# Triple products of an interaction network: two 64-column strips of the array, a shorter second stream, and a regrouped tile

## The edit

The first product is issued as two matmuls, of weight columns 0 to 63 and 64 to 126, whose outputs lie in PSUM partitions 0 to 63 and 64 to 126. The second is issued as two matmuls of 64 and 33 columns (89 and 8 columns of zeros, for which `pairs` has 8 more columns) and streams the 10 fields that are kept, 40 columns. The other PE work of a tile stands in three places: after bank 1, after bank 4 and after the last bank. `y_now` becomes a part of `late`.

```diff
-                    ins = nc.tensor.matmul(
-                        acc_first[n % 2][0:FIRST, FIELDS1 * G * x:FIELDS1 * G * (x + 1)],
-                        pairs[half % 2][:, t, 0:FIRST],
-                        diag[half % 2][:, t, :, :].rearrange("p j g -> p (j g)"), start=True, stop=True)
+                    for lo, hi in ((0, STRIP), (STRIP, FIRST)):
+                        ins = nc.tensor.matmul(
+                            acc_first[n % 2][lo:hi, FIELDS1 * G * x:FIELDS1 * G * (x + 1)],
+                            pairs[half % 2][:, t, lo:hi],
+                            diag[half % 2][:, t, :, :].rearrange("p j g -> p (j g)"), start=True, stop=True)
...
-                    ins = nc.tensor.matmul(
-                        acc_second[n % 2][0:SECOND, SECOND_FIELDS * G * x:SECOND_FIELDS * G * (x + 1)],
-                        pairs[half % 2][:, t, FIRST:COLS],
-                        diag[half % 2][:, t, SECOND_FROM:FIELDS1, :].rearrange("p j g -> p (j g)"),
-                        start=True, stop=True)
+                    for lo, hi in ((0, STRIP), (STRIP, PADDED - FIRST)):
+                        ins = nc.tensor.matmul(
+                            acc_second[n % 2][lo:hi, KEPT * G * x:KEPT * G * (x + 1)],
+                            pairs[half % 2][:, t, FIRST + lo:FIRST + hi],
+                            diag[half % 2][:, t, FIELDS1 - KEPT:FIELDS1, :].rearrange("p j g -> p (j g)"),
+                            start=True, stop=True)
...
             def tile(i, q, look=True):
                 for n in range(BANKS_PER_TILE):
                     triple_banks(i, BANKS_PER_TILE * q + n)
-                    if look and n in (LOOK8_AFTER, LOOK10_AFTER):
-                        look_up(i, q, 2, int(n == LOOK10_AFTER))
-                    if n == CROSS_AFTER:
+                    if n == SUMS_AFTER:
                         sum_cross(i, q - 1)
-                    if n == PAIRS_AFTER:
+                        if look:
+                            look_up(i, q, 2, 0)
                         sum_pairs(i, q - 1)
-                    if n in MLP_AFTER:
-                        mlp_result(i, q - 1, MLP_AFTER[n])
-                sum_triples(i, q, 0, TRIPLES_FIRST)
-                mlp_result(i, q - 1, LATE_RESULT)
-                sum_triples(i, q, TRIPLES_FIRST, FIELDS)
-                mlp_result(i, q - 1, RESULTS - 1)
+                    if n == MIDDLE_AFTER:
+                        for r in MIDDLE_RESULTS:
+                            mlp_result(i, q - 1, r)
+                for r in LAST_RESULTS:
+                    mlp_result(i, q - 1, r)
+                if look:
+                    look_up(i, q, 2, 1)
+                for lo, hi, r in SUMS_BY:
+                    sum_triples(i, q, lo, hi)
+                    mlp_result(i, q - 1, r)
```

More of the change, by code:

```diff
@@ L61 @@
 FIELDS1 = FIELDS + 1
-SECOND_FROM = 4
-SECOND_FIELDS = FIELDS1 - SECOND_FROM
 KEPT = NC + 1
+STRIP = P // 2
+SECOND_STRIP = STRIP // 2 + 1
+PADDED = FIRST + STRIP + SECOND_STRIP
+assert FIRST > STRIP and COLS <= PADDED
 ROW_B = NA * FIELDS
@@ L122, in build @@
         sums = sums_flat[:, :].rearrange("p (j c) -> p j c", c=W)
-        pairs = [sb(f"pairs{i}", [P, HALF, COLS])[:, :, :] for i in range(2)]
+        pairs = [sb(f"pairs{i}", [P, HALF, PADDED])[:, :, :] for i in range(2)]
         diag = [sb(f"diag{i}", [P, HALF, FIELDS1, G])[:, :, :, :] for i in range(2)]
@@ L172, in build @@
         zero_one = sb("zero_one", [P, 2])
-        late = sb("late", [P, max(FIELDS1 * FIRST, 8 * BLOCK)])
+        late = sb("late", [P, max(FIELDS1 * FIRST, 9 * BLOCK)])
         z = late[:, 0:2 * BLOCK].rearrange("p (m n) -> p m n", n=BLOCK)
@@ L189, in build @@
         identity_b = sb("identity_b", [P, P], BF16)
-        y_now = sb("y_now", [1, BLOCK])
+        y_now = late[0:1, 8 * BLOCK:9 * BLOCK]
         row_int = sb("row_int", [P, PER8 + PER10], mybir.dt.int32)
@@ L259, in build @@
         JOBS = WIDE2_FROM + len(wide2_jobs)
-        CROSS_AFTER, PAIRS_AFTER = 1, 2
+        SUMS_AFTER = 1
         FIRST_RESULTS = 4
         EARLY_AFTER = {1: 4, 3: 5, 5: 6}
[L268 to L273, removed]
+        MIDDLE_AFTER, MIDDLE_RESULTS = 4, (0, 1)
+        LAST_RESULTS = (2, 3)
+        SUMS_BY = ((0, 9, 4), (9, 18, 5), (18, FIELDS, 6))
+        EARLY_LOOK8, EARLY_LOOK10 = 6, 2
         IDS_AFTER = 3
@@ L411, in set_ones @@
                     nc.vector.memset(pairs[h][:, :, WITHIN:FIRST], 1.0).then_inc(ones_ready, 1)
-                dve.wait_ge(ones_ready, n + 2)
+                    nc.vector.memset(pairs[h][:, :, COLS:PADDED], 0.0).then_inc(ones_ready, 1)
+                dve.wait_ge(ones_ready, 2 * (n + 2))
             for n in range(2):
@@ L914, in second_tile @@
                     triple_banks(0, BANKS_PER_TILE + n)
-                    if n == LOOK8_AFTER:
+                    if n == EARLY_LOOK10:
                         look_up(0, 2, 0, 1)
@@ L918, in second_tile @@
                         mlp_result(0, 0, EARLY_AFTER[n])
-                    if n == BANKS_PER_TILE - 2:
+                    if n == EARLY_LOOK8:
                         look_up(0, 3, 0, 0)
@@ L1022, in copy_triples @@
                     trip2[0:SECOND, :, tokens].rearrange("p j (t g) -> p t j g", g=G),
-                    acc_second[n % 2][0:SECOND, 0:BANK_STEPS * SECOND_FIELDS * G].rearrange(
-                        "p (t j g) -> p t j g", j=SECOND_FIELDS, g=G)[:, :, SECOND_FIELDS - KEPT:SECOND_FIELDS, :]
-                ).then_inc(triples_copied, 1)
+                    acc_second[n % 2][0:SECOND, 0:BANK_STEPS * KEPT * G].rearrange(
+                        "p (t j g) -> p t j g", j=KEPT, g=G)).then_inc(triples_copied, 1)
             def copy_second_sum(i, q):
@@ L1061, in tile @@
                     copy_triples(i, BANKS_PER_TILE * q + n)
-                    if n == CROSS_AFTER:
+                    if n == SUMS_AFTER:
                         copy_second_sum(i, q - 1)
-                    if n == PAIRS_AFTER:
                         copy_first_sum(i, q - 1)
[L1066 to L1069, removed]
+                    if n == MIDDLE_AFTER:
+                        for r in MIDDLE_RESULTS:
+                            copy_result(i, q - 1, r)
+                for r in range(len(MIDDLE_RESULTS), RESULTS):
+                    copy_result(i, q - 1, r)
             dense_by_feature()
```

## The computation

```python
e = jnp.stack([tbl_0[ids[:, 0]], ..., tbl_25[ids[:, 25]]], axis=1)   # 2048 x 26 x 32
x1 = einsum('bik,bjk,hij->bhk', e, e, W1) + b1[None, :, None]
x2 = einsum('bik,bjk,hij->bhk', x1, e, W2) + b2[None, :, None]
z = jnp.sum(jnp.concatenate([x1, x2], axis=1), axis=-1)               # 2048 x 256
h = jnp.concatenate([z, dense_ctx], axis=1)
h = jnp.maximum(h @ W_top1 + b_top1, 0.0)
h = jnp.maximum(h @ W_top2 + b_top2, 0.0)
y = h @ W_top3
```

## The kernel as it stood

| what | value |
| --- | --- |
| median of three runs | 499.95 us |
| the profiled execution | 499.86 us, span 497.7 us |
| PE busy | 467.3 us (94%) |
| DVE busy | 374.9 us (75%) |
| POOL busy | 332.5 us (67%) |
| ACT busy | 199.3 us (40%) |
| chain that ended last | PE 87%, DVE 9% |
| one tile on PE, from its first bank (246.93 us) to the next tile's (273.95 us) | 27.02 us |

### Profiler output for the unedited kernel

How to read it: one execution, slowest core, us unless ns; L and a number is a source line. 1 busy time by engine, 2 the same in 40 slices (tenths; PEclk the granted TensorE clock), 3 DMA queues, 4 the chain that set the end, 5 groups by cost and what they waited for, 6 DMA issues and landing times.

```text
span 497.7 us, 12855 instructions
## 1 busy us (share of the span) xinstructions
PE 467.3 (94%) x4720; PEld 445.7 (90%) x4720; DVE 374.9 (75%) x1323; ACT 199.3 (40%) x521; POOL 332.5 (67%) x328
## 2 busy tenths in 40 slices
PE   2994888889999999999999999999999999999997
PEld 1553887879999999999999999999999999999995
DVE  5989999689969797886959595968869595849000
ACT  7648523404334252424242433425242424243432
POOL 6878877777777777777777777777777777500000
PEclk9997989999999999999999999999999999999999
DMA  7511020012121202011121111120201112100000
GB/s 262 197 22 44 13 59 15 13 25 51 23 52 18 56 14 58 13 41 32 25 47 23 49 22 50 18 54 12 60 13 31 41 25 47 22 6 12 7 8 0
DMA packets 22043, 19.64 MB, mean 39 GB/s; under 512 B 7080, under 2 KB 18800, under 8 KB 22016
## 3 DMA queue, kind: packets, MB, share of 16 engines
q1 hardware_dynamic: 11776, 14.04, 8.9%
q0 software_dynamic: 10240, 5.26, 7.3%
HBM read 16.23 MB, written 0.01 MB: 33 GB/s over the span
## 4 chain that ended last, share of the span: by engine, by line
PE 87%; DVE 9%; DMA 1%; issue 1%; ACT 1%; SPq 0%; DVEq 0%; ACTq 0%
PE acc_first L783 22%; PE acc_z L809 18%; PE acc_second L792 15%; PE acc_look L708 6%; PE acc_mlp L869 6%; PE acc_z L818 4%; PE acc_mlp L860 4%; PE acc_mlp L861 3%; DVE late L463 3%; PE acc_mlp L875 2%; PE acc_mlp L734 1%; DMA weights<-in_L_rec_W 1%; DVE pairs L634 1%; DVE diag L631 1%; DVE pairs L650 1%; PE acc_z L837 1%
## 5 line engine op out<-in xcount | busy, mean ns | idle before, releaser
L401 POOL DMA_INDIRECT rows<-in_tbl,ids_all x320 | 331.6, 1036 | 99.3 <-issue 97.2
L783 PE MATMUL acc_first<-diag,pairs 128*127 128x108 f32 x1024 | 139.1, 279 | 9.6 <-DVE pairs L650 9.6
L783 PEld LDWEIGHTS acc_first<-diag,pairs 128*127 128x127 f32 x1024 | 124.7, 193 | 13.9 <-DVE pairs L650 8.0
L792 PE MATMUL acc_second<-diag,pairs 128*89 128x92 f32 x1024 | 102.6, 244 | 0.0
L809 PE MATMUL acc_z<-trip,weights 127*128 127x128 f32 x832 | 98.0, 276 | 1.2 <-ACT weights L975 0.8
L1016 ACT COPY trip<-acc_first 127x432 f32<-127x432 f32 x128 | 66.4, 519 | 80.7 <-PE acc_first L783 78.4
L809 PEld LDWEIGHTS acc_z<-trip,weights 127*128 127x128 f32 x832 | 95.3, 192 | 1.5 <-ACT weights L975 1.0
L792 PEld LDWEIGHTS acc_second<-diag,pairs 128*89 128x89 f32 x1024 | 93.7, 159 | 0.0
L631 DVE COPY diag<-raw 32x416 f32<-32x416 f32 x128 | 71.2, 557 | 26.8 <-PE acc_second L792 23.5
L634 DVE TENSOR_TENSOR pairs<-raw 128x288 f32<-128x288 f32 (+8 forms) x288 | 71.3, 321 | 0.0
L650 DVE TENSOR_TENSOR pairs<-raw 128x288 f32<-128x288 f32 x128 | 56.0, 449 | 0.0
(11 more groups left out here) (101 smaller groups left out, 421.4 us busy)
## 6 DMA issues: line engine op xcount, KB each, us to landing
ids_int<-in_ids_small SPq DMA_DIRECT2D x17, 384.0 KB, 3.6
rows<-in_tbl,ids_all POOLq DMA_INDIRECT x320
gram<-trip SPq DMA_DIRECT2D x112, 8.5 KB
trip<-trip SPq DMA_DIRECT2D x90, 18.0 KB
weights<-in_L_rec_W SPq DMA_DIRECT2D x2, 512.0 KB, 10.1
top<-in_W_top SPq DMA_DIRECT2D x2, 512.0 KB, 10.3
pairs<-in_rows_small SPq DMA_DIRECT2D x1, 800.0 KB, 8.3
trip<-trip SPq DMA_DIRECT2D x32, 8.5 KB
```

The lines of the kernel that those rows point to most:

```text
L401: nc.gpsimd.indirect_dma_start(out=rows[t % 2][:, EMB * f:EMB * (f + 1)], out_offset=None, in_=tables[f], in_offset=bass.IndirectOffsetOnA ...
L783: ins = nc.tensor.matmul(acc_first[n % 2][0:FIRST, FIELDS1 * G * x:FIELDS1 * G * (x + 1)], pairs[half % 2][:, t, 0:FIRST], diag[half % 2][ ...
L792: ins = nc.tensor.matmul(acc_second[n % 2][0:SECOND, SECOND_FIELDS * G * x:SECOND_FIELDS * G * (x + 1)], pairs[half % 2][:, t, FIRST:COLS] ...
```

## A guess before measuring

PE was taken to bound the kernel at 27.02 us a tile. Saving 1.2 to 2.4 us a tile, limited by POOL's gathers (floor 478 us; 486 us with PE just keeping up), gave 484 us, range 476 to 503 us.

## Measured

New time over old: 0.9677, so faster.

The changed kernel takes 483.24 us (median of four runs, 481.99 to 486.0), the kernel before 500.03 us in the same comparison: a ratio of 0.9677, 95% interval 0.9631 to 0.9724. The profiled execution has a span of 480.9 us; before it was 497.7 us, so 16.8 us are to be accounted for.

A forecast was written before the change was run, and what follows sets the result against it.

The forecast's parts named there:

- What bounds a bank: Triple products on PE: weight loads, not streamed columns, set the pace, about 0.88 ns a column; 112 and 80 ns a record.
- What the strips save: Triple products in two strips: loads and streams run side by side, saving 0.33 us a bank, 2.6 us a tile.
- Both terms: A pair of first records costs 95 ns, not 112; a pair of second records 56 ns, not 80.
- What the changes of shape take back: More instructions and changes between strips and whole array may take back half or more, leaving a saving of 1.2 to 2.4 us.
- What reaches the end: Kernel end: not all of PE's saving arrives, because POOL's 320 gathers with issue gaps fill 430.9 us without pause.
- the floor: After the gathers, the last tile's remaining work ends near a span of 476 us, 478 us of time.
- The forecast path: After 430.9 us of gathers: landing and transpose, two DVE halves of 7.4 us, four banks, sums, closing chain of 12.0 us.
- the likeliest case: Between the gather floor, 478 us of time, and PE just keeping up, 1.0 us saved in 14 tiles, 486 us.
- The forecast's own tile: A tile on PE falls from 27.02 us to 24.6 to 25.8 us.
- The strongest way to a slower kernel: Strips' streams run one after the other: 1.5 us a bank for first records, near 570 us; slower had chance 0.24.

## Afterwards

### Why the prediction was right

The forecast was 484 us, between 476 and 503; measured were 483.24 us. The main cause of the 3.2% is that two matmuls in different 64-column strips of the array run at the same time. A pair of strips of the first product takes 92.5 ns where the single record of 127 weight columns took 111 ns, and a bank (both products for four groups of tokens, eight banks to a tile) 1.20 us instead of 1.53 us. With both halves sent to the same strip a pair took 185 ns and the kernel 559.88 us. With the strips undone and the rest kept, a tile took 27.02 us again, exactly that of the kernel before, and the kernel 510.84 us.

**What bounds a bank.** The prediction read from two durations that weight columns, not streamed ones, set the pace on the whole array (it had 112 ns for 127 columns and 80 ns for 89). That held: on the whole array a bank took 1.53 us with 92 streamed columns in the second product and 1.53 us with 40.

**What the strips save.** Forecast: 95 ns a pair in the first product, the cost of its stream, and 56 ns in the second, the cost of a load of 64 weight columns; 0.33 us a bank and 2.6 us a tile. Measured: 92.5 and 58 ns, 0.33 us a bank. Both terms held. That the stream sets the pace of the first product in strips is borne out by the second: with 92 instead of 40 streamed columns a pair took 79 ns, 0.86 ns a column in either product, a tile 26.53 us instead of 25.11 us, and the kernel 493.96 us. With 40 columns it is not the stream, which at 0.86 ns a column would take 34 ns; the 58 ns are 0.91 ns for each of the 64 weight columns, near the 0.87 to 0.89 ns of the whole array. That the load is the limit there is argued from this ratio; no run changed it alone.

**What the changes of shape take back.** Forecast: as much as half of the 2.6 us or more, leaving a tile of 24.6 to 25.8 us. Measured: 0.24 us for each place of other work, 0.73 us a tile, leaving 25.11 us. With the strips and ten fields in the old order, other work in seven places, the tile was 26.09 us and the kernel 487.92 us; so the regrouping is worth 1.0 us a tile, but only with the strips. By itself it made the kernel 0.5% slower. The Trainium skill says in TensorEngine Tiling (Array Packing), Key Properties, that tiles of the array can load weights and multiply in parallel and that a change of tiling mode drains the engine. The traces here agree with both: 92.5 ns a pair in two strips against 185 ns in one, and 0.24 us for a trip out of the strips and back.

**What reaches the end.** The prediction said that the gathers never pause and would cap the gain. They do. PE saves 1.91 us in a tile at its own pace, and does so in five of the six tiles from the third tile's start on; then it has caught up with the gathers, and the next seven tiles take 26.01 us on average, PE waiting for pairs and the vector engine for rows (57.2 us in the whole kernel, 19.3 us before). Of the chain that ended last, 89% are now gathers and their issue gaps; before, 87% was PE. With 14 instead of 20 gathers a tile (the rows of six fields left out) the changed kernel took 474.44 us, its tiles 25.11 us until the start of the last but one.

**The term that was mis-sized is the floor.** The prediction put the floor of the gathers at a span of 476 us and the result somewhat above it, with PE just keeping up. In fact PE was faster than the gathers, and the kernel ends on that floor, which lies 5 us higher, at 480.9 us. The forecast path went from the last gather, taken to end at 430.9 us, through the transpose and both halves of the vector work, to about 450 us, and then through four banks, the sums and the closing chain: 6 + 8 + 12 us. The last gather ended at 434.46 us, 3.6 us later: 1.6 us at the start of the kernel, which the sum of the gathers and their gaps does not hold, and 2.0 us by which that sum grew (432.9 us). Landing and transpose took 0.7 us less than forecast. And the measured path leaves the vector engine after the first half: PE started on that half at 445.22 us and then had a whole tile of its own work, eight banks with the previous tile's cross products and perceptron among them, and the sums: 23.7 us, until 468.91 us, where the forecast had 21.4 us. The second half was ready at 452.5 us, before PE came to it at 453.18 us. With the closing 12.0 us that is 480.9 us. So the number came out this close by luck: the floor was set too low by about as much as the likeliest case was set above it, for a reason that did not apply. The forecast's own tile of 24.6 to 25.8 us was already shorter than the 26.05 us or so that 20 gathers took in the steady part of the kernel before: in its own terms PE gained on the gathers, and did not just keep up.

**The other side.** The strongest way to a slower kernel was that the streams of the strips run one after the other, near 570 us. The kernel that was forced into this took 559.88 us; the hardware didn't do it by itself.

### What to carry to other kernels

Where a matmul costs as much as its weight columns, splitting it into two column strips runs the halves side by side, and then a long stream is the cost: shorten it in the same change, as far as the pace of the narrower load (here 58 ns for 64 weight columns against 0.86 ns a streamed column). The three parts of this change need each other: the ten fields and the regrouping gave 27.02 us a tile without the strips, as before, and the strips with neither would have taken about 25.11 + 1.42 + 0.98 = 27.5 us (an estimate from the two kernels that each lacked one part; it was not run). When one engine paces a kernel by 1 us a tile over the next, a larger gain needs the next one (here 20 gathers of 1.3 us) to shrink as well.

### Not expected

- A shorter stream on the whole array cost time through the clock. With the strips undone and 40 streamed columns the granted clock stayed at 0.50 (1.2 GHz) from the first triples at 46.38 us, after 6.52 us of waiting, until past 72 us, though PE was busy all the time between 48 and 72 us. With 92 streamed columns and the same order of work it was 0.80 from 48 to 56 us and 1.00 (2.4 GHz) after that. The two spans are 506.5 and 500.2 us. In the strips, with 40 columns, it was 0.83 from 48 to 56 us. Why the shorter stream did this is open.
- A wait of 2.36 us at the start of the third tile was followed by a granted clock of 0.66 from 112 to 117 us and a tile longer by 1.6 us; in the kernel before, a wait of 1.94 us in that place was followed by a clock of 1.00. The length of the wait doesn't explain it: with the tile regrouped alone the clock was 0.66 from 112 to 117 us after only 2.02 us, with 23 fields in the strips it was 1.00 after 2.32 us.
- Records in different strips do not start in the order of the program: in the changed kernel the first record of a bank starts at 246.83 us in one strip, ahead of the last record of the bank before it in the other, at 246.89 us.
- A trip out of the strips and back costs the same 0.24 us whether there are three a tile or seven.
